# Loopless attention with masks made ahead, late key normalisation, an early first gather and a last stage in half-token steps

### What does this kernel compute?

```python
q = einsum('bsd,ed->bse', x, Wq)      # 32 heads of 128; k and v: 8 heads each
q = rope(rmsnorm(q, q_norm_w)); k = rope(rmsnorm(k, k_norm_w))
kc = k_cache[block_table]; vc = v_cache[block_table]        # 16 pages of 32 keys for each sequence
scores = einsum('bqhd,bkhd->bhqk', q, concat(kc, k)) * SCALE
scores = where(valid, scores, -1e30)                        # by the cache length of the sequence
o = einsum('bhqk,bkhd->bqhd', softmax(scores), concat(vc, v))
x = x + einsum('bse,de->bsd', o, Wo)
```

### What does the change do?

It has six parts. In the key groups of qkv, VectorE turns the raw keys, as it does the queries, and ScalarE applies the factor one step later (scale_k); before, VectorE multiplied by the factor first and GpSimd did part of the turning. The factors of the queries are worked out in small steps over the first value group (q_root_step) and no longer at its start. All cached keys are turned by the end of the first value group, two in each of its steps, so that GpSimd copies the pages of the first sequence, and SyncE loads its new keys and queries, within the last value group. In attend the hardware loop is gone (every tile is written out), there are two masks, and each is made within the sequence before. The weights of project and the first half of the first heads are loaded within attend's last tile. In project a step is half the tokens of one head: four heads on the first half, then the same four on the second. Some buffers move (adst shares qb0's memory; res, ob and the second half of the heads lie in the memory of kc and of the first heads).

```diff
+        def turns(g, t):
+            if g < GQK:
+                return [(g - GQ) * NT + t]
+            return [GK * NT + 2 * t, GK * NT + 2 * t + 1] if g == GQK else []
...
+                def scale_k(n):
+                    a.wait_ge(rr_done, NQ + n + 1)
+                    a.wait_ge(rs_step, 4 * n + 4)
+                    for h in range(4):
+                        at = slice(HD * h, HD * (h + 1))
+                        scaled = nc.scalar.activation(rr[:, n % 4, at], rr[:, n % 4, at], ACT.Copy,
+                                                      scale=rstd[:, n % 2, h:h + 1])
+                    scaled.then_inc(kr_done, 1)
...
-                def q_roots():
+                def q_root_step(t):
                     step = lambda ins, n: (ins.then_inc(rsq_step, 1), dve.wait_ge(rsq_step, n))
-                    dve.wait_ge(rootq_done, 1)
...
-                            nc.vector.tensor_tensor(four(nn[:, i, :]), four(pp[:, t % NP, :]),
-                                                    rstd[:, i, :].unsqueeze(2).to_broadcast([P, 4, HD]), ALU.mult)\
-                                .then_inc(pj_read, 1)
...
+                pool.wait_ge(rsq_step, 4 + 4 * BT)
+                pool.wait_ge(kt_done, NTURN)
+                for n in range(NPP):
+                    copy_page(nc, keep, keep["kg0"], n, numbers[n]).then_inc(page0_copied, 1)
+                pool.wait_ge(page0_copied, NPP)
...
+def copy_page(nc, keep, kg, n, number):
+    return nc.gpsimd.tensor_copy(kg[:, n].rearrange("p h s -> p (h s)"),
+                                 keep["kc"][:, bass.ds(number, 1)].rearrange("p o h s -> p (o h s)"))
...
         def tiles(eng, body):
-            body(0, 0, True)
-            with eng.Fori(0, NT // 2 - 1) as i:
-                body(2 * i + 1, 1, True)
-                body(2 * i + 2, 0, True)
-            body(NT - 1, 1, False)
+            for j in range(NT):
+                body(j, j % 2, j < NT - 1)
...
+                        if not more and m == 1:
+                            for z in range(2):
+                                sp.wait_ge(o_stored[z], 16 * (B // 4))
+                            for c in range(2):
+                                load_weight(sp, keep, c)
+                            load_heads(sp, dict(keep, on=[keep["on0"]]), 0, 0)
...
+                        m = k // HK
+                        if k < NU and (more or m < BT - 1):
+                            if k % HK == 4:
+                                factors(BT * j + m + 1, (m + 1) % 2)
+                            if k % HK == 6:
+                                mask_of(BT * j + m + 1, (m + 1) % 2)
...
+def load_weight(sp, keep, c):
+    sp.dma_start(keep["woT"][:, c % 2].rearrange("p r e -> p (r e)"),
+                 keep["wo_s"][:, REP * c:REP * (c + 1), :].rearrange("p r e -> p (r e)")).then_inc(keep["wo_full"][c % 2], 16)
+def load_heads(sp, keep, c, h):
+    bh = B // 2
+    sp.dma_start(keep["on"][c % 2][:, bh * h:bh * (h + 1)].rearrange("p b r s -> p b (r s)"),
+                 keep["o_s"][:, bh * h:bh * (h + 1), REP * S * c:REP * S * (c + 1)]).then_inc(keep["on_full"][c % 2][h], 16)
...
+        steps = [(c, h, r) for c in range(HK) for h in range(2) for r in range(REP)]
...
+                for z in range(2):
+                    sp.wait_ge(o_stored[z], 16 * (B // 2))
+                load_heads(sp, keep, 0, 1)
+                for h in range(2):
+                    load_heads(sp, keep, 1, h)
+                sp.dma_start(res[:, :, :], x1_s[:, :, :]).then_inc(res_full, 16)
...
-                for n in range(HQ):
-                    i, last = n % 2, n == HQ - 1
-                    pe.wait_ge(wl_done, n + 1)
-                    for t in range(NT):
...
+                for q, (c, h, r) in enumerate(steps):
+                    last = (c, r) == (HK - 1, REP - 1)
+                    pe.wait_ge(wl_done, REP * c + r + 1)
+                    pe.wait_ge(ol_done, q + 1)
+                    if (c, r) == (1, 0):
+                        pe.wait_ge(res_full, 16)
+                    for i in range(NT // 2):
```

More of the change, by code:

```diff
@@ L669, in qkv @@
         ssq = sb("ssq", [P, NT * GQ * 4])
-        rootq, y0q, vyq, rstdq = (squares[:, i, NT * GQ * 4 * n:NT * GQ * 4 * (n + 1)] for i in range(2) for n in range(2))
+        rootq, y0q, vyq, rstdq = (nn[:, i, NT * GQ * 4 * n:NT * GQ * 4 * (n + 1)] for i in range(2) for n in range(2))
         rstd = sb("rstd", [P, 2, 4])
@@ L730, in transposes_of @@
                 fn(g - 1, NT - LAG + t)
-        def turn_of(g, t):
-            return (g - GQ) * NT + t
-        assert (GK + GV) * NT == PAGES // 4 * 2
+        def turns(g, t):
+            if g < GQK:
+                return [(g - GQ) * NT + t]
+            return [GK * NT + 2 * t, GK * NT + 2 * t + 1] if g == GQK else []
+        NTURN = PAGES // 4 * 2
+        assert (GK + 2) * NT == NTURN and GV > 1
         with nc.Block() as block:
@@ L798, in group @@
                                 load_o(2 * g + 2 + i, i, 4 * g + 2 * i + 2)
[L799 to L802, removed]
+                        if kind != "q":
+                            for n in turns(g, t):
+                                j = n // 2
+                                if n % 2 == 1 and j + 2 < PAGES // 4:
+                                    load_k(j + 2, j % 2, 2 * j + 2)
                         if t % 2 == 0 and load:
@@ L815, in _ @@
                 group(GQK, "v", None, False)
-                for g in range(GQK + 1, GQK + GV):
-                    group(g, "v", None, False)
                 for i in range(2):
@@ L820, in _ @@
                     sp.wait_ge(qs_done[i], 16 * NQK // 2)
+                sp.wait_ge(rsq_step, 4 + 4 * BT)
+                sp.dma_start(keep["kg0"][:, NPP].rearrange("p h s -> p (h s)"),
+                             kn_s[:, 0:1].rearrange("d o x -> d (o x)")).then_inc(k0_full, 16)
+                sp.dma_start(keep["qb0"][:, :, :].rearrange("p g n -> p (g n)"),
+                             q_s[:, 0:1, 0:HK // 2].rearrange("d o g x -> d (o g x)")).then_inc(k0_full, 16)
+                for g in range(GQK + 1, GQK + GV):
+                    group(g, "v", None, False)
+                sp.wait_ge(k0_full, 2 * 16)
+                for i in range(2):
                     sp.wait_ge(vs_done[i], 16 * GV * NT // 2)
@@ L868, in body @@
                                 .then_inc(sq_done, 1)
[L869 to L875, removed]
+                        if kind == "k" and s == NQ:
+                            a.wait_ge(ss_done, NQ)
                             nc.scalar.activation(rootq, ssq[:, :], ACT.Sqrt, bias=eps[:, :]).then_inc(rootq_done, 1)
+                        if kind != "q" and NQ < s <= NQK:
+                            scale_k(s - NQ - 1)
                         if kind == "q" and t % 2 == 1:
@@ L884, in body @@
                         if kind != "q":
-                            k_copy(g, t)
+                            for n in turns(g, t):
+                                k_copy(n)
                         if t % 2 == 0 and more(g):
@@ L888, in body @@
                         transposes_of(g, t, kind, q_out)
+                        if kind == "k":
+                            a.wait_ge(ss_done, s + 1)
+                            ge(a, rs_step, 4 * (s - NQ) - 4)
+                            nc.scalar.activation(root[:, t % 2, :], ss[:, t % 2, :], ACT.Sqrt, bias=eps[:, :])\
+                                .then_inc(root_done, 1)
                 groups(a, body)
@@ L917, in sum_squares @@
                     nc.vector.tensor_reduce(dst, four(squares[:, i, :]), mybir.AxisListType.X, ALU.add).then_inc(ss_done, 1)
-                def q_roots():
+                def q_root_step(t):
                     step = lambda ins, n: (ins.then_inc(rsq_step, 1), dve.wait_ge(rsq_step, n))
-                    dve.wait_ge(rootq_done, 1)
[L923 to L929, removed]
+                    if t == 0:
+                        dve.wait_ge(rootq_done, 1)
+                        step(nc.vector.reciprocal(y0q, rootq), 1)
+                    if t == 1:
+                        step(nc.vector.scalar_tensor_tensor(vyq, ssq[:, :], EPS, y0q, ALU.add, ALU.mult), 2)
+                        step(nc.vector.scalar_tensor_tensor(vyq, vyq, -0.5, y0q, ALU.mult, ALU.mult), 3)
+                    if t == 2:
+                        step(nc.vector.scalar_tensor_tensor(rstdq, vyq, 1.5, y0q, ALU.add, ALU.mult), 4)
+                    if t >= BT:
+                        b = t - BT
+                        by_token = rstdq.rearrange("p (t g r) -> p t g r", g=GQ, r=4)
+                        by_head = keep["q_rstd"][:, :].rearrange("p (t b g) -> p t b g", b=BT, g=GQ)
                         for r in range(4):
@@ L955, in body @@
                             swapped.then_inc(pj_read, 1)
-                            sum_squares(ssq[:, :].rearrange("p (t g r) -> p t g r", g=GQ, r=4)[:, t, bass.ds(g, 1), :]
```

(142 more changed lines are left out.)

87 lines of the change are left out of this document (22 added, 65 removed).

### Where does the old version spend its time?

The page is one execution under the profiler, slowest core; times in us unless marked ns, Lnnn a source line. Parts: engine busy times, 40 slices in busy tenths (PEclk is TensorE's granted clock), DMA queues, the critical chain, the costliest instruction groups (busy, mean ns, idle before and its releaser), DMA issues. The chain is left out here.

```text
span 1643.1 us, 28390 instructions
## 1 busy us (share of the span) xinstructions
PE 1554.7 (95%) x8798; PEld 1298.6 (79%) x8798; DVE 905.0 (55%) x2332; ACT 705.3 (43%) x1786; POOL 487.1 (30%) x869
## 2 busy tenths in 40 slices
PE   7799999898999999978899999899999999979999
PEld 6677777444888888766699999899989999968887
DVE  4211111522666666862677777777777777723334
ACT  3212120101444444433466666566656666622322
POOL 1100000000333334730655554455445545200000
PEclk9899999998999999989899999999999999989999
DMA  4300020002456565456455555455545555464441
GB/s 161 83 26 25 25 81 1 30 32 78 147 180 190 166 194 178 148 161 215 159 186 185 191 183 189 150 194 181 192 146 185 182 192 192 153 218 154 154 154 52
DMA packets 168995, 234.51 MB, mean 143 GB/s; under 512 B 21051, under 2 KB 111323, under 8 KB 167708
## 3 DMA queue, kind: packets, MB, share of 16 engines
q1 hardware_dynamic: 149740, 164.69, 31.4%
q0 software_dynamic: 18432, 67.12, 12.2%
q10 hardware_dynamic: 688, 1.07, 0.2%
HBM read 174.10 MB, written 58.72 MB: 142 GB/s over the span
## 5 line engine op out<-in xcount | busy, mean ns | idle before, releaser
L1353 PE MATMUL pS<-kg,qb 128*128 128x288 f32 (+1 forms) x1024 | 284.8, 401 | 31.2 <-POOL kg L1242 18.6
L1261 ACT ACTIVATE pr<-pr,nmax 128x544 f32<-128x544 f32 x256 | 192.0, 750 | 236.7 <-DVE nmax L1309 231.9
L1376 PEld LDWEIGHTS pO<-pT,vg 128*128 128x128 f32 x2048 | 269.4, 192 | 13.4 <-ACT pT L1270 0.3
L1376 PE MATMUL pO<-pT,vg 128*128 128x128 f32 x2048 | 270.6, 275 | 0.2 <-ACT oo L1278 0.2
L1309 DVE CUSTOM_DVE_ANT_0 pr<-pS,mask,rstd_b 128x544 f32<-128x544 f32 x256 | 200.7, 784 | 80.0 <-PE pS L1353 69.3
L1353 PEld LDWEIGHTS pS<-kg,qb 128*128 128x128 f32 x1024 | 176.4, 192 | 69.0 <-DVE nmax L1309 21.8
L1242 POOL COPY kg<-kc 128x256 f32 x512 | 195.0, 431 | 86.8 <-PE pS L1353 82.2
L1073 PE MATMUL pp<-wTh_q,xh 128*128 (+1 forms) x384 | 160.5, 418 | 11.9 <-DVE qvo L943 7.5
L1362 PE MATMUL pP<-ident,pr 128*128 128x128 f32 x1024 | 160.5, 279 | 0.3 <-DVE pTn L1330 0.3
L1075 PE MATMUL pp<-wTh_q,xl 128*128 (+1 forms) x384 | 152.2, 396 | 0.0
L1074 PE MATMUL pp<-wTl_q,xh 128*128 (+1 forms) x384 | 152.0, 396 | 0.0
(11 more groups left out here) (182 smaller groups left out, 2633.8 us busy)
## 6 DMA issues: line engine op xcount, KB each, us to landing
q_s<-qvo SPq DMA_DIRECT2D x64, 256.0 KB, 2.3
qb<-q_s SPq DMA_DIRECT2D x64, 256.0 KB, 4.2
o_s<-oo SPq DMA_DIRECT2D x32, 512.0 KB, 5.5
o_in<-o_s SPq DMA_DIRECT2D x16, 1024.0 KB, 9.7
vn<-v_s SPq DMA_DIRECT2D x192, 64.0 KB, 2.7
on<-in_L_cond_Wo_dram SPq DMA_DIRECT2D x16, 512.0 KB, 4.8
wo_s<-wo SPq DMA_DIRECT2D x16, 512.0 KB, 3.5
kn<-in_L_cond_k_cache_dram SPq DMA_DIRECT2D x16, 512.0 KB, 4.2
```

The lines of the kernel that those rows point to most:

```text
L1261: nc.scalar.activation(pr[:, k % 4, 0:NKEY], pr[:, k % 4, 0:NKEY], ACT.Exp, bias=nmax[:, i:i + 1], scale=-1.0, accum_out=total[:, i:i + 1] ...
L1353: mm = nc.tensor.matmul(pS_keys[:, keys], qb[h // HH][:, h % HH, :], kg[m % 2][:, first_page:end_page, h, :], start=True, stop=True)
L1376: nc.tensor.matmul(out, vg[m % 2][:, c, HD * h:HD * (h + 1)], pT[:, i, P * c:P * (c + 1)], start=(c == 0), stop=False)
```

### How fast was the old version?

| | |
|---|---|
| time, median of 3 (range) | 1644.84 us (1644.74 to 1647.22) |
| profiled execution: time, span | 1644.88 us, 1643.1 us |
| TensorE busy | 1554.7 us, 95% of the span |
| VectorE busy | 905.0 us, 55% |
| ScalarE busy | 705.3 us, 43% |
| GpSimd busy | 487.1 us, 30% |
| granted TensorE clock, mean | 0.979 of full speed |

### Did it help?

Faster: a run takes 3.6% less time than it did.

The changed kernel takes 1586.81 us (median of 4, 1584.94 to 1587.23) where the kernel before took 1645.07 us beside it: ratio 0.9641, 95% interval 0.9624 to 0.9658, 58 us faster.

The account below looks back on a forecast made before the run. The prediction took TensorE, busy 95% of the span, to bound every stage touched, so gains must come from its waits. Its terms summed to 41 us off 1645, giving 1604 us, with a range of 1592 to 1620.

Parts of the forecast that it names:

- Masks: In attention, before each sequence but the first: 31 waits of 12.4 us in all; masks made earlier gain 10 us.
- Loop: The other two waits for GpSimd, 6.4 us together, were taken for the loop's turn; without it 5 us gained.
- Late keys, with a shorter tail: Late key normalisation in qkv's key groups and a shorter tail together give perhaps 3 us.
- Query factors: At the first value group: a TensorE wait of 7.5 us, spread over eight steps, gains 7 us.
- First gather: Before the first scores: 12.2 us wait for GpSimd's page copies; copies and set-up move under the last value group, 7 us gained.
- start of project: Wait of 11.1 us, 8.0 of it the load of the heads; loading the first half before gains 7 us.
- Clock: Fewer falls of TensorE's granted clock after idle stretches gain 2 us.
- The rival: Written-out attention fetches instructions: three 4.0 us TensorE stalls in each of seven further tiles cost 84 us, ending at 1688 us.

### Why was the prediction wrong in size and right in direction?

- **Main cause.** The change gained 58 us and not 41 because TensorE's waits cost more than the profile lists for them, and the prediction had priced them at the list or below. Span and busy time show it: of 57.6 us gained in the span 40.9 were idle time and 16.7 were "busy" time of the same 8798 matmuls.
- **The step that failed** is the premise that, with TensorE busy 95% of the span, a gain must come out of its listed waits; busy time was put at nothing but for 2 us of clock. The idle time gained in the key groups, the value groups, before the first scores, in attention and before project is 2.9, 6.4, 7.5, 16.4 and 7.8 us, and the forecasts for these were 3, 7, 7, 15 and 7: the idle time was forecast well. The busy time behind the miss is 4.1 us in the key groups at full clock, 2.5 in the value groups and 9.6 in attention. By an estimate from the stretches at half clock (6.2 us at 0.53 and 3.3 us at 0.50) some 4.6 us of it are the clock's; the rest goes to waits hidden inside the records, as the masks and the keys below show.
- **Masks (10 us forecast).** This was the largest miss. The prediction took 31 waits of 12.4 us in all, one in front of each sequence but the first, and kept 10. With each mask alone made again at the start of its own sequence the kernel took 1603.0 us for 1586.8, 16.2 us more, while the listed waits grew by 8.4 us only. A wait is counted from the modelled end of the last matmul's record, while the next one would have started 0.16 us before that end; and the scores behind a wait took 1.18 us for 1.08. Per sequence 0.28 us were listed and 0.54 lost. The premise that VectorE has room for a mask made earlier held: with masks ahead a sequence takes 19.55 us (19.75 at most between the second and the thirtieth).
- **Loop (5 us forecast).** That the two waits of 3.0 and 3.4 us for GpSimd were the hardware loop's turns was right, although the list named page copies. With the loop alone put back the kernel took 1598.15 us, 11.3 more: 7.3 at the two jumps and 3.2 in the sequences behind them, where the granted clock was 0.93 and 0.92. In the kernel before it was 8.4 us, as the clock fell behind one jump only.
- **Late keys, with a shorter tail (3 us forecast).** The step failed by its size, and no row stood behind the 3: the keys alone gave 7.0 us in their own groups, and with the keys normalised early again the kernel took 1595.74 us, 8.9 more, of which 1.0 is a longer stretch at the low clock where attention begins. The list showed 2.6 us there. VectorE's chain from the squares to the factor stood between two projections, two of its instructions took 0.87 and 1.17 us for 0.16 beside GpSimd's share of the turning, and each wait of TensorE was short, spread over 16 steps of 3.65 to 4.8 us. How much is the order and how much GpSimd's share stays open. The tail gave nothing: project took 182.8 us from first to last matmul and 3.5 from there to the end in both.
- **Query factors (7 us forecast).** Worked out at once again, with all else as changed, they cost 4.8 us (1591.65 us), not 7, because half of the 7.5 us wait was VectorE's arrears from the key groups. The parts overlap: the value groups took 63.8 us before and 54.9 after; with the factors alone undone they took 59.2, with the keys alone 55.6. So 3.9 of the 8.9 us come back only with both undone. Part of the 8.9 is the clock's, which had stood at 0.53 for 6.2 us behind the old wait.
- **First gather and start of project (7 us each).** Both right: the wait in front of the first scores fell from 12.2 to 4.7 us and the one in front of project from 11.1 to 3.3, so 7.5 and 7.8 us by the traces. The second half of the heads arrived in time: project's matmuls show no idle time. These two were not undone on the chip.
- **Clock (2 us).** It fell behind idle stretches as forecast, but no row stood behind the 2 us, and it was no small extra: in the stretch behind the old wait for the query factors alone, 6.2 us at 0.53 did the work of some 3.3, and 3.3 us at 0.50 behind the loop's second jump that of some 1.7. Neither fall is left.
- **The rival** (written-out attention stalls for its instructions) did not occur: between sequences 2 and 31 of the changed kernel the time of a unit (one head group of one sequence) stayed at 2.44 to 2.45 us but for single units. With the loop put back it was the jumps around which transfers on the queues for instructions came close together: three of 16 KB within some 8 us, against 11 to 22 us from one to the next in the changed kernel.

Undone one by one, the four parts cost 16.2, 11.3, 4.8 and 8.9 us; with 7.5 and 7.8 us of the two others that is 56.5 of the 58.3 us. That the sum comes so near is in part chance: the loop cost 8.4 us in the kernel before and not 11.3, the keys' 8.9 hold 1.0 that is not theirs, and 3.9 us of the value groups are in none of the four. Firmer is the account by stretches: 7.0, 8.9, 8.0, 26.1 and 7.8 us make 57.8, against 57.6 in the span.

### What carries over to other kernels?

Price a stall of a TensorE stream by the distance from start to start of the same instruction in a disturbed and an undisturbed round, not by the list of waits: the list misses the overlap of records, the slower first matmul and the time at the lower clock, here half of the masks' cost and over half of the keys'. Where a wait names a producer that sits at a loop's turn, look at the other engines' timelines there: if all of them pause, it is the jump. Where a wait names VectorE, compare its instructions with the same ones elsewhere in the trace: here some took up to seven times as long beside GpSimd's. Before adding up waits of neighbouring stages, see whether the later one is the arrears of the earlier.

### What did the hardware show that was not expected?

- A turn of the hardware loop over two tiles halted engines for 2 to 4 us (GpSimd 2.6 and 2.1 us of "issue", ScalarE 3.2 and 3.4, TensorE 3.2 and 3.8), and TensorE's granted clock fell to its half level (1.2 GHz) behind both: 0.50 from 1000.66 to 1003.58 us, behind the first. In the kernel before, behind a wait of 3.0 us at the first jump, it stayed full.
- The same instruction on VectorE, the mask of 128x512, took 678 ns on average where it was made in front of the maximum and 480 ns where it was made between units. In front of the maximum 30 of 32 ran wholly beside GpSimd's page copies and took 629 to 689 ns; the two that did not took 479 and 482. Made between units, none ran beside the copies.
- Two small VectorE instructions of the factor's chain (128x4, each reading two tiles) took 0.87 and 1.17 us when started beside GpSimd's addition of 128x512, and 0.16 us otherwise; the chain's reciprocal, which reads one, took 0.18 us beside GpSimd's work and without it.
